# Query blocks 0 to 5 of a pair of heads in one go, and guard sums over 256 columns, in a four-layer transformer kernel

**Trace summary.** One profiled execution on the slowest core, in us unless ns is written; L12 is line 12 of the kernel. 1 busy time (PEld: TensorE's weight loads), 2 busy tenths in 40 slices (PEclk: granted clock), 3 DMA queues, 4 the chain that ended last, 5 costly groups with the idle time before them and its releaser, 6 DMA issues.

```text
span 2049.6 us, 56363 instructions; the slowest of 8 cores (2045.7 to 2049.6 us)
## 1 busy us (share of the span) xinstructions
PE 1968.1 (96%) x21439; PEld 965.0 (47%) x21439; DVE 928.7 (45%) x1749; ACT 1460.2 (71%) x1475; POOL 639.7 (31%) x820
## 2 busy tenths in 40 slices
PE   7999999999999999999999999998999999999998
PEld 3444454445444444444444444444444444444444
DVE  5556358543532233333464468874532233333222
ACT  2646774595099988999879243431099979999797
POOL 3766454521242013233432022221331022223330
PEclk9999999999999999999999999998999999999999
DMA  5464326343110031110336703233200010111331
GB/s 126 62 124 100 79 52 159 81 105 94 52 33 12 2 68 38 33 33 23 125 133 131 120 1 124 83 119 112 69 13 12 2 33 32 34 39 45 127 123 63
DMA packets 51301, 144.27 MB, mean 70 GB/s; under 512 B 6240, under 2 KB 12384, under 8 KB 50784
## 3 DMA queue, kind: packets, MB, share of 16 engines
q1 hardware_dynamic: 29808, 109.10, 15.6%
q0 software_dynamic: 19504, 31.46, 10.5%
q10 hardware_dynamic: 1728, 0.11, 0.1%
HBM read 138.55 MB, written 33.55 MB: 84 GB/s over the span
## 4 chain that ended last, share of the span: by engine, by line
PE 80%; ACT 7%; issue 5%; DVE 4%; POOL 3%; DMA 0%; ACTq 0%; DVEq 0%; POOLq 0%; SPq 0%
PE psx L1161 19%; PE psd L1133 18%; PE psd L1076 9%; ACT MISC L1210 6%; PE psd L1093 6%; PE psd L1097 6%; PE psd L1069 5%; PE psx L1076 4%; PE psx L1093 2%; PE psx L1069 2%; PE psx L1097 1%; PE psd L1054 1%; PE psd L1079 1%; POOL MISC L1589 1%; DVE MISC L1466 1%
## 5 line engine op out<-in xcount | busy, mean ns | idle before, releaser
L1210 ACT ACTIVATE MISC<-psd,NEGC 128x1024 bf16<-128x1024 f32 x1312 | 1343.1, 1143 | 344.6 <-PE psd L1133 226.5
L1161 PE MATMUL psx<-VT,MISC 128*128 128x65 bf16 x10368 | 536.3, 194 | 23.3 <-ACT MISC L1210 12.9
L1161 PEld LDWEIGHTS psx<-VT,MISC 128*128 128x128 bf16 x10368 | 393.7, 97 | 315.6 <-issue 310.6
L1133 PE MATMUL psd<-XA,KT 64*128 64x256 bf16 x4096 | 386.3, 273 | 17.6 <-ACT MISC L1210 14.0
L1133 PEld LDWEIGHTS psd<-XA,KT 64*128 64x128 bf16 x4096 | 129.4, 94 | 284.0 <-issue 272.9
L1552 POOL TENSOR_TENSOR MISC<-KT 128x512 bf16<-128x512 bf16 x96 | 101.3, 1056 | 480.5 <-DVE KT L1321 259.0
L1076 PE MATMUL psd<-XB,MISC 128*128 128x512 bf16 x768 | 226.7, 379 | 1.5 <-DVE MISC L1349 1.3
L1406 DVE RECIPROCAL RC<-psx 128x4 f32<-128x4 f32 x192 | 34.5, 180 | 275.5 <-PE psx L1161 273.9
L1069 PE MATMUL psd<-W,XB 128*128 128x512 bf16 x384 | 106.7, 379 | 0.0
L1595 POOL TENSOR_TENSOR XB<-XB 128x1024 f32<-128x1024 f32 x32 | 75.0, 2351 | 100.0 <-DMA XB<-Xs 100.0
L1097 PE MATMUL psd<-XA,KT 128*128 128x512 bf16 x456 | 105.3, 379 | 0.0
(11 more groups left out here) (193 smaller groups left out, 2305.7 us busy)
## 6 DMA issues: line engine op xcount, KB each, us to landing
Xs<-XA SPq DMA_DIRECT2D x32, 512.0 KB, 2.7
XB<-Xs SPq DMA_DIRECT2D x32, 512.0 KB, 3.4
XA<-xin SPq DMA_DIRECT2D x16, 512.0 KB, 4.5
MISC<-fWk SPq DMA_DIRECT2D x16, 512.0 KB, 4.4
MISC<-fWq SPq DMA_DIRECT2D x16, 512.0 KB, 3.4
MISC<-fWo SPq DMA_DIRECT2D x16, 512.0 KB, 3.6
Xs<-XB SPq DMA_DIRECT2D x16, 512.0 KB, 3.0
XA<-Xs SPq DMA_DIRECT2D x16, 512.0 KB, 3.9
```

The lines of the kernel that those rows point to most:

```text
L1133: ins = mm(pd[:, h * 512 + kb * 256 + q0:h * 512 + kb * 256 + 256], ks[64 * h:64 * h + 64, :], q[64 * h:64 * h + 64, q0:], start=True, sto ...
L1161: ins = mm(o[:, g0:g0 + 65], w, vhead(2 * c["m"] + kb, 2 * p + h), start=c["first"] and kb == 0 and qb == 0 and h == 0, stop=c["last"] and ...
L1210: s_.activation(RING[i % NRING], PSD[P.slot[i]][:], AF.Exp, bias=NEGC[:, nc_:nc_ + 1], scale=ASCALE if L == "a" else 1.0).then_inc(aX, 1)
```

**Timings so far.**

| | us |
|---|---|
| time, median of 3 runs | 2052.34 (2050.86 to 2053.43) |
| profiled execution | 2051.48 |
| span of its slowest core | 2049.6 |
| TensorE matmul busy | 1968.1 (96%) |
| ScalarE busy | 1460.2 (71%) |
| VectorE busy | 928.7 (45%) |
| GpSimd busy | 639.7 (31%) |

**Task.**

```python
# x: 8 x 2048 x 1024, 16 heads of 64
x = x + _L0_attn_a_ref(_layernorm(x, axis=-1), Wq, Wk, Wv, Wo)
# in it
q, k, v = x @ Wq.T, x @ Wk.T, x @ Wv.T          # split into heads
scores = jnp.einsum('bhtc,bhkc->bhtk', q, k) * 64 ** -0.5
scores = jnp.where(causal, scores, -jnp.inf)
attn = jax.nn.softmax(scores, axis=-1)
out = jnp.einsum('bhtk,bhkc->bhtc', attn, v)    # heads joined again
return out @ Wo.T
```

**Modification.** In the list of units of the causal layer (`"a"`) each pair now has blocks 0 to 5 in a row; before, all pairs had 0 to 3, and then all had 4 and 5. Blocks 6 and 7 follow as before. The guard of the causal layer takes, on VectorE, the larger of the squares of columns 0 to 255 and 256 to 511 (job `sm`) and sums 256 columns; the maximum runs over 256 sums, which bounds each of the sums of before. The first loads of the weights wait for an input tile to land, and no longer for its statistics.

```diff
         if L == "a":
-            lst += [(p, c) for p in range(NP) for c in range(4)]
-            lst += [(p, c) for p in range(NP) for c in (4, 5)]
+            lst += [(p, c) for p in range(NP) for c in range(6)]
...
-            group(("N", L, x, p, s), len(ks), prio, ks, "DVE", 0.7)
+            job(("sm", L, x, p, s), "DVE", 0.35, prio - 1000, ks)
+            group(("N", L, x, p, s), 1, prio, [("sm", L, x, p, s)], "DVE", 0.42, each=0.11)
...
-        job(("wv", L, j), "POOL", 1.2, -5.5 if j == 0 else 0.3, [("wq", L, 2, 0)] if j else [("ln1", "x", 1)], 2097152)
+        job(("wv", L, j), "POOL", 1.2, -5.5 if j == 0 else 0.3, [("wq", L, 2, 0)] if j else [("xl", "x", 2)], 2097152)
...
-                pre = [("ln1", "x", 0)]
+                pre = [("xl", "x", 0)]
...
-                        t.wait_ge(gSQ, n[("sq", L, x, p, s)])
+                        t.wait_ge(vSM, n[("sm", L, x, p, s)])
...
-                    return mm(o, ONES[:], SQ[P.sqslot[(L, x, p, sets_of(L)[s][i])]], start=st, stop=sp)
+                    w = 256 if L == "a" else CH
+                    return mm(o[:, 0:w], ONES[:], SQ[P.sqslot[(L, x, p, sets_of(L)[s][0])]][:, 0:w],
+                              start=st, stop=sp)
...
-                        ins = v_.reduce_max(KMX[:, kc:kc + 1], o, AX.X)
+                        ins = v_.reduce_max(KMX[:, kc:kc + 1], o[:, 0:256 if L == "a" else CH], AX.X)
...
+                elif k == "sm":
+                    _, L, x, p, s = st
+                    v.wait_ge(gSQ, n[("sq", L, x, p, s)])
+                    a = SQ[P.sqslot[(L, x, p, s)]]
+                    v_.tensor_tensor(a[:, 0:256], a[:, 0:256], a[:, 256:512], ALU.max).then_inc(vSM, 1)
...
-                        g.wait_ge(vL1, n[("ln1", "x", 1)])
+                        g.wait_ge(dXX[2], nd[("xl", "x", 2)])
...
-                        g.wait_ge(vL1, n[("ln1", "x", 0)])
+                        g.wait_ge(dXX[0], nd[("xl", "x", 0)])
```

More of the change, by code:

```diff
@@ L887, in build_program @@
     for e, kind in (("DVE", "ln1"), ("DVE", "ln2"), ("DVE", "pr"), ("DVE", "ba2"), ("DVE", "ba1"),
-                    ("DVE", "bst1"), ("DVE", "bst3"), ("ACT", "bst2"), ("ACT", "ysq"),
+                    ("DVE", "bst1"), ("DVE", "bst3"), ("DVE", "sm"), ("ACT", "bst2"), ("ACT", "ysq"),
                     ("POOL", "rs"), ("POOL", "sq"), ("POOL", "sa"), ("POOL", "mk"), ("POOL", "neg"), ("POOL", "ob"),
@@ L926, in build_program @@
     vG, vLU, vLO, vB1, vB3 = (sem("v_gate"), sem("v_lu"), sem("v_luo"), sem("v_bst1"), sem("v_bst3"))
+    vSM = sem("v_max")
     vA1, vA2, vSF, vNG = sem("v_ba1"), sem("v_ba2"), sem("v_self"), sem("v_ngam")
```

**Estimate beforehand.** TensorE was taken to set the pace in the causal layer. From 2052.3, minus 6.9 (narrower sums), minus 1 (earlier loads), plus 6 (new gaps), minus 2 (filler) gave 2048.4, leaned to 2047.5 us; range 2036 to 2060.

**Effect.** Change in run time: +2.0%.

| | before | after |
|---|---|---|
| median of all runs, us | 2052.27 (2050.86 to 2053.43) | 2092.77 |
| profiled span, us | 2049.6 | 2090.8 |
| ratio to before | | 1.0196 (1.0176 to 1.0216) |

The change makes the kernel 40.5 us slower.

A forecast was written before the change was run, and what follows sets the result against it.

The forecast's parts named there:

- That TensorE's work and its gaps set the time, with ScalarE far from full: Causal layer: TensorE sets the pace, busy 19.1 of 20 us during first projections and 17.9 in the thinnest stretch shown.
- 6 us of new gaps where the projections are packed: Blocks 0 to 3, pairs 0 to 6: 48 us of packed projections crowd VectorE and GpSimd, adding 6 us of TensorE gaps.
- Later, projections and output projections last longer as filler, which closes about 2 us of gaps: Later in the causal layer: longer-lasting projections and output projections fill TensorE's gaps, gaining about 2 us.
- The slower case: Packed projections wait for weight slots, evictions or GpSimd; TensorE idles 18 us, about 2061 us; chance of slower 0.26.
- 6.9 us from the narrower sums: Causal guard on TensorE: 64 sums go from 512 to 256 columns, 0.108 us each, taking 6.9 us off the path.
- the terms cancel as said: Guard on VectorE: an added maximum of two halves per sum and a reduction half as wide about cancel.
- 1 us from earlier loads at the start: Kernel start: earlier weight loads may gain about 1 us, though the start hangs mostly on the input's normalisation.

**Why the prediction was wrong.**

The forecast was 2047.5 us, and the kernel took 2092.77. The main cause of the loss is the order of the weight loads under the new order of the blocks: with the weights loaded pair by pair, and the blocks in the new order, the kernel took 2056.65 us.

Block 4 of pair 0 comes fifth, but its weights wait for the slots that pair 6 uses before it, so TensorE first does nearly all Q and K projections of the first two chunks (1024 tokens), and with them much of the value projections. ScalarE has no exponential for 96 us (72.9 to 169.0 us). All Q, K and value projections are done by 300 us, and the output projections can't start before pair 7 has its first block, at 372.5 us. From 300 to 375 us, the dry stretch, TensorE then has only 53 attention tiles, an estimated 27 us of work in 75 us. What was missed there, exponentials and output projections alike, is not caught up: at 375 us 136 exponentials are left, 37 more than in the kernel before, and from 420 to 480 us ScalarE is busy 59.86 of 60 us. At about 1 us each these 37 make an estimate of 37 us, near the 42.9 us that the order of the blocks cost.

- **That TensorE's work and its gaps set the time, with ScalarE far from full: right for the first 200 us only, which is where the rows of the prediction end.** From 420 to 480 us ScalarE was full already in the kernel before (60.00 of 60 us), so what ScalarE doesn't do early can cost time later. What counts besides is that there is always other work to put between the tiles. The order of the blocks cost 42.9 us (2092.77 us, against 2049.86 us with the old order and the new guard, the sums that bound the exponent), although TensorE has the same attention, projections and output projections to do.
- **6 us of new gaps where the projections are packed: right in place, and in size by luck.** From 40 to 180 us TensorE idled 140 - 127.40 = 12.6 us, before 140 - 132.49 = 7.5 us: 5.1 us more. But with the old order of the blocks and the new guard, where nothing is packed, it idled 10.8 us, 3.3 us more than before. That leaves some 2 us for the packing itself.
- **"Later, projections and output projections last longer as filler, which closes about 2 us of gaps": this is the step that failed.** Filler is work put between the attention tiles. Packing projections early spends them while ScalarE is idle. They are missing later, and not one Q or K projection ran from 300 to 420 us, where before they lasted beyond 360 us. The output projections, which before started at 204.3 us, started at 372.5 us. The term stood at 2 us gained. It has the wrong sign, and what it left out is most of the 42.9 us that the order cost.
- **The slower case was named in the wrong place.** It was put in waits for slots, evictions and GpSimd within the packed stretch, 18 us; TensorE stayed busy there, 127.40 of 140 us. The loss came 120 us later.
- **6.9 us from the narrower sums: the size was off.** With the new guard and the old order of the blocks the kernel gained 2.7 us, the earlier first loads included. The recorded matmul fell from 378 to 271 ns, by 107 ns, as the forecast had it; but it now waits for the maximum on VectorE, 5.9 us more in all than it waited for the squares before. On VectorE itself the terms cancel as said: the maximum takes 292 ns, the reduction 425 instead of 691 ns. The Trainium skill, "TensorE: Matmul & The Clock Gate", section "Back-to-back issue gap", has columns over 2.4 plus 2.5 ns for a single gap at the full clock, about 216 ns for 512 columns and, an estimate by that formula, 109 ns for 256. The fall of 107 ns in the recorded duration agrees with the difference.
- **1 us from earlier loads at the start: not there.** The first projection starts at 22.82 us, before at 22.00 us; it waits for the transposed input, which ScalarE has copied by 22.6 us, while the first weights, issued at 8.0 and 8.8 us, land within 8 us.

Two tempting readings of the dry stretch do not carry the loss. Its granted clock of 0.61, a mix of 1.2 and 2.4 GHz in a stretch where TensorE was busy 54.16 of 75 us, looks like the price. With useless matmuls in the gaps the clock was 1.00 and the time 2091.44 us, 1.3 us less. By the Trainium skill, "TensorE: Matmul & The Clock Gate", section "Terms", the penalty is about the time at the lower clock times what is lost of it: 75 us at a mean of 0.61 would be some 58 us at half clock and 29 us lost, an estimate. The run does not bear it out: of the 20.8 us that TensorE stood idle in the stretch at the low clock, about 9 ended with an exponential and 9 with VectorE's scaling of a finished block. And the slow pace, 53 tiles in 75 us: with scores issued one tile at a time 70 tiles passed, and the end moved by 4.4 us only, as the output projections were left over instead (the last started at 525.5 us, against 531.4).

Open: with the weights loaded pair by pair the kernel is still 6.8 us above the one with the old order and the new guard. Output projections that start at 308.8 us and a thin stretch at 60 to 80 us are both there; no run tells them apart.

**What to carry to other kernels.**

Work that fills an engine's gaps is a stock: before an order is changed, ask for every stretch what fills it, when that becomes ready and when it is spent. A strict order of loads into a few slots is part of the order of the work; if units are reordered, the loads have to follow. A low clock or a slow pace in a stretch may be a sign of missing work and worth little when mended by itself: here 1.3 and 4.4 us of 42.9.

**What had not been expected of the hardware.**

In the dry stretch, from 300 to 375 us, the clock cost almost nothing: 0.61 against 1.00, with useless matmuls in the gaps, moved the pace from 75 / 53 = 1.42 to 75 / 57 = 1.32 us a tile and the end by 1.3 us. TensorE's busy time rose from 54.16 to 66.38 us there with only 4 more tiles of useful work, so busy time alone would have told the wrong story. A matmul of half the columns took 107 ns less, an estimated 6.9 us over 64 of them, and with one elementwise step of 292 ns put before each, TensorE waited 5.9 us more; the kernel gained 2.7 us.
